# One tile earlier: moving the input loads in the ScalarE queue, and splitting the buffer-free wait of an expert's two weight matrices

## The chip, the cores and the metric

One core of a Trainium2 chip runs the whole program. The metric is the device time of one execution in microseconds (us), the median of several executions.

## What is computed

A block of a hybrid model on 4 × 1024 tokens of width 256, all in float32: a Mamba-2 style state space layer with a gate, then a mixture of experts with 64 experts, each token sent to 6 of them, beside a shared expert. Each half sits between a layer norm before and a layer norm after, with a residual. The change touches only the routed experts:

```python
router_logits = x @ gate_w.T
probs = jax.nn.softmax(router_logits, axis=-1)
topk_w, topk_idx = jax.lax.top_k(probs, K)              # K = 6 of E = 64
topk_w = topk_w / jnp.sum(topk_w, axis=-1, keepdims=True)
combine = jnp.sum(jax.nn.one_hot(topk_idx, E, dtype=x.dtype) * topk_w[..., None], axis=1)
h = jax.nn.silu(jnp.einsum('th,eih->tei', x, experts_w1))   # 256 -> 176
y = jnp.einsum('tei,ehi->teh', h, experts_w2)               # 176 -> 256
routed_out = jnp.einsum('teh,te->th', y, combine)
```

## The kernel before, in words

The program is written engine by engine, each engine's instructions in the order in which the code writes them, with semaphores between the engines. Its stages follow each other: `prepare` and `scan` (the state space layer), `route` and `tables` (router, shared expert, scatter of the normed rows into one region of `x_rows` per expert, and the tables that say which tile of 128 rows belongs to which expert), `experts`, and `combine` (sum of the six results of each token, layer norm, residual).

`experts` (line 1460 on) works through 228 tiles of 128 rows, four to a round of the hardware loop (`WIDE = 4`, 57 rounds), sorted by expert. Up to 64 experts come one after the other, so a weight pair serves some 3.6 tiles. For a tile n the steps are:

- `load_x` (1653, ScalarE's queue): the page number is read from a table into a register, and a DMA brings 128 rows of `x_rows` (256 values, and the row's six experts, targets and weights) into `xe`, one of four buffers.
- `turn` (1545, TensorE): two 128 × 128 transposes into PSUM; `keep_xT` (1605, VectorE) copies them out.
- `pick` (1610, VectorE): two small operations on the loaded row that pick out, by the tile's expert, the row's target and its routing weight; each ends in a read of the accumulator. The second one signals `weight`.
- `up` (1552, TensorE): the product with `w1`; then `tanh` (1658, ScalarE) and `silu` (1628, VectorE).
- `turn_hidden` (1566, TensorE) and `keep_hT` (1663, ScalarE): the hidden tile transposed.
- `down` (1573, TensorE): the product with `w2`; it signals `y`.
- The scaled copy out of PSUM (1684, ScalarE), called `ys` here after its output, which signals `y_kept`; `targets` (1619, VectorE) makes the row numbers, and `scatter` (1525, GpSimd) sends the tile to `y_rows`.

The engines run these steps for several tiles at once. In its iteration n TensorE does turn(n+3), up(n+2), turn_hidden(n+1), down(n); VectorE does keep_xT(n+3), silu(n+2), targets(n), pick(n+3); ScalarE does tanh(n+2), keep_hT(n+1), ys(n), and last load_x(n+6). A load overwrites the buffer of tile n+2, so it waits until that tile has been turned and picked (`turned`, `weight` of n+2). The numbers n+3, n+2 and so on are written out by hand in the loops, and an engine never goes past an instruction of its own that waits.

SyncE's queue loads the weights (`load(e)`, 1508): four buffers (`WB = 4`) hold four experts' pairs. `freed[e]` is the number of tiles up to the end of expert e−4, so `y ≥ freed` says that expert e−4's last `down` is done; a second wait says that all earlier weights have landed. `up` of an expert's tile waits for both matrices of that expert (1558).

Of the kernel before, what the change touches and what calls it, by code (L numbers as in the profile page):

```python
# [39 lines left out]
LEAD = 4  # L40
# [3 lines left out]
def done(n, back=0):  # L44

    return n + 1 + LEAD - back


def wait_alone(eng, sem, value, passed):

    eng.wait_ge(sem, value)
    eng.sem_inc(passed, 1)
# [1402 lines left out]
def experts(nc, once, c, tok, dram, x_rows, y_rows):  # L1460
# [8 lines left out]
    WIDE = 4  # L1469
# [5 lines left out]
    with loop_semaphores(nc, names) as s, ExitStack() as ctx:  # L1475
        def sb(name, shape, dt=F32):
            return ctx.enter_context(nc.sbuf_tensor(name, shape, dt))
# [14 lines left out]
        weight = sb("p5_weight", [128, WIDE, 1])  # L1492
# [10 lines left out]
        def rounds(eng):  # L1503
            return eng.value_load(tok["rounds"][0:1, 0:1], min_val=1, max_val=MAXT // WIDE)

        @block.sync
        def _(sp):
            def load(e):
                freed = sp.value_load(tok["freed"][0:1, bass.ds(e, 1)], min_val=0, max_val=MAXT)
                sp.wait_ge(s["y"], freed + LEAD)  # L1510
                sp.wait_ge(s["w_loaded"], 32 * e + LEAD)
                sp.dma_start(w1[:, bass.ds(e % WB, 1), :].rearrange("p a b -> p (a b)"),
                             dram["w1"][bass.ds(e, 1)].rearrange("a p b -> (a p) b")).then_inc(s["w_loaded"], 16)
                sp.dma_start(w2[:, bass.ds(e % WB, 1), :].rearrange("p a b -> p (a b)"),
                             dram["w2"][bass.ds(e, 1)].rearrange("a p b -> (a p) b")).then_inc(s["w_loaded"], 16)

            with sp.Fori(0, WB) as e:
                load(e)

            with sp.Fori(WB, NE) as e:  # L1520
                load(e)
            sp.wait_ge(s["w_loaded"], 32 * NE + LEAD)
# [128 lines left out]
        @block.scalar  # L1651
        def _(act):
            def load_x(n, q):

                page = act.value_load(tok["page"][0:1, bass.ds(n, 1)], min_val=0, max_val=PAGES * PAGE // 128 - 1)
                act.dma_start(xe[:, q], pages[bass.ds(page, 1)].rearrange("a p r -> (a p) r")).then_inc(s[f"x_loaded{q}"], 16)

            def tanh(n, q):
                act.wait_ge(s["h"], done(n))
                act.wait_ge(s["silu"], done(n, 2))  # L1660
                nc.scalar.activation(th[:, q % 2], ps_h[q % 2][:, 0:EI], ACT.Tanh, scale=0.5).then_inc(s["tanh"], 1)  # L1661

            def keep_hT(n, q):
                act.wait_ge(s["h_turned"], done(n))
                act.wait_ge(s["y"], done(n, 2))
                nc.scalar.activation(hT[:, q % 2], ps_t[q % 2][0:EK, 0:2 * TILE], ACT.Copy).then_inc(s["hT"], 1)  # L1666

            for n in range(WIDE):
                load_x(n, n)
            tanh(0, 0)  # L1670
            for n in range(2):
                act.wait_ge(s["weight"], done(n))
                act.wait_ge(s["turned"], done(n))
                load_x(n + WIDE, n)
            tanh(1, 1)
            keep_hT(0, 0)
            with act.Fori(0, rounds(act)) as it:
                for q in range(WIDE):
                    n = WIDE * it + q
                    tanh(n + 2, (q + 2) % WIDE)  # L1680
                    keep_hT(n + 1, (q + 1) % WIDE)
                    act.wait_ge(s["y"], done(n))
                    act.wait_ge(y_scattered[q], 16 * it + 16)
                    nc.scalar.activation(ys[:, q], ps_y[q % 2][:, 0:H], ACT.Identity, scale=weight[:, q]).then_inc(s["y_kept"], 1)  # L1684
                    act.wait_ge(s["weight"], done(n + 2))
                    act.wait_ge(s["turned"], done(n + 2))
                    load_x(n + 2 + WIDE, (q + 2) % WIDE)
            n_rounds = rounds(act)
            for q in range(WIDE):
                wait_alone(act, s[f"x_loaded{q}"], 16 * n_rounds + 16 + (16 if q < 2 else 0) + LEAD, s["act_passed"])  # L1690
# [226 lines left out]
```

## Time and profile before

| | |
|---|---|
| Device time, median of 3 executions | 1796.13 us (1795.72 to 1798.85) |
| The profiled execution's own time | 1804.54 us |
| Its span, first to last instruction | 1802.7 us |
| Granted TensorE clock, mean of the span | 0.926 of full speed |
| TensorE matmul (PE) busy | 1468.6 us, 81% |
| VectorE (DVE) busy | 1178.7 us, 65% |
| ScalarE (ACT) busy | 789.1 us, 44% |
| GpSimd (POOL) busy | 655.5 us, 36% |
| Expert stage, from the first weight load to the last tile's copy | some 1129 to 1682 us of the span |

How to read it: times are microseconds from the start of the span. PE is TensorE's matmul row and PEld its weight load. Busy time counts compute instructions alone: reading a register from a table, waiting on a semaphore and issuing a DMA take time of an engine's instruction stream but are not "busy". ACTq and SPq rows are such stream instructions of ScalarE and SyncE. "Idle before it, and what ended it" says which engine or DMA released a waiting instruction; "issue" there means that nothing in the profile released it, so the engine's own instruction stream had not yet come to it.

### The profile page before, as it was taken

The page shows a single profiled execution, that of the slowest core. Times are in us where ns is not written, and L with a number is a line of the kernel's source. Part 1 is how long each engine was busy: PE and PEld are TensorE (multiplying, and loading weights), DVE is VectorE, ACT ScalarE, POOL GpSimd, SP SyncE. Part 2 cuts the span into 40 slices and gives each one's busy share as a digit, 9 for nine tenths or more (in the row PEclk, how much of TensorE's full clock was granted, in tenths as well). Part 3 has the DMA queues.
Part 4 walks back from the last instruction along what each step waited for, and adds up shares of the span by engine and source line. Part 5 has one row for each costly group of instructions (what it writes and reads, how often), then busy time and mean ns, then how long its engine had stood idle before and what let it go on. Part 6 is the DMA issues. An engine that isn't in the chain of part 4 may idle for free. (4 is left out here: it accounts for less than half of the span.)

```text
span 1802.7 us, 42551 instructions
## 1 busy us (share of the span) xinstructions
PE 1468.6 (81%) x11754; PEld 1128.5 (63%) x11755; DVE 1178.7 (65%) x4493; ACT 789.1 (44%) x2166; POOL 655.5 (36%) x680
## 2 busy tenths in 40 slices
PE   4759999999999999955867740788888988889797
PEld 3547777777677777733444520677777777777686
DVE  3348998989989889847788852455555555555222
ACT  3536666665666565522323110344444444444111
POOL 5221322223222233202677775344333444443100
PEclk9969999999999899866978875899999999999899
DMA  4122222332223322201232332545445555554585
GB/s 131 46 94 95 93 93 93 118 114 93 93 93 122 110 93 93 94 25 56 87 127 100 109 110 84 166 152 160 154 149 161 155 165 157 159 155 136 205 295 201
DMA packets 103877, 222.55 MB, mean 123 GB/s; under 512 B 18706, under 2 KB 62356, under 8 KB 103828
## 3 DMA queue, kind: packets, MB, share of 16 engines
q1 hardware_dynamic: 47056, 127.15, 21.9%
q0 software_dynamic: 20352, 57.37, 8.4%
q10 hardware_dynamic: 36420, 37.44, 7.7%
q8 instruction: 23, 0.38, 0.1%
q14 instruction: 26, 0.21, 0.0%
HBM read 97.51 MB, written 124.39 MB: 123 GB/s over the span
## 5 line engine op out<-in xcount | busy, mean ns | idle before, releaser
L1529 POOL DMA_INDIRECT y_rows<-p_y,p_to x228 | 218.6, 959 | 329.6 <-ACT p_y L1684 293.6
L1579 PE MATMUL p_y<-p_w,p_hT 88*128 x912 | 235.5, 380 | 0.0
L1561 PE MATMUL p_h<-p_w,p_xT 128*128 x920 | 192.2, 332 | 50.1 <-DVE p_xT L1608 25.8
L1324 POOL DMA_INDIRECT x_rows<-row,scatter_to x192 | 189.4, 986 | 100.0 <-issue 56.5
L1661 ACT ACTIVATE p_th<-p_h 128x176 f32<-128x176 f32 x230 | 72.9, 317 | 331.8 <-PE p_h L1561 318.9
L1632 DVE SCALAR_TENSOR_TENSOR p_h<-p_th,p_h 128x176 f32<-128x176 f32 x230 | 77.7, 338 | 201.5 <-ACT p_th L1661 200.9
L704 POOL TENSOR_TENSOR small<-small,c_minus_half 128x1 f32<-128x1 f32 x32 | 17.6, 550 | 498.5 <-DVE small L823 498.5
L1561 PEld LDWEIGHTS p_h<-p_w,p_xT 128*128 128x128 f32 x920 | 138.6, 191 | 82.6 <-issue 79.1
L640 ACT ACTIVATE xbd<-xdt 32x128 f32<-32x128 f32 x512 | 157.1, 307 | 68.1 <-DVE xdt L770 62.5
L1579 PEld LDWEIGHTS p_y<-p_w,p_hT 88*128 88x128 f32 x912 | 155.4, 190 | 12.5
L724 DVE SCALAR_TENSOR_TENSOR acc<-xw,c_conv_w,acc 128x128 f32<-128x128 f32 x480 | 146.8, 356 | 22.5 <-ACT acc L609 17.9
L698 POOL TENSOR_TENSOR v<-r_dAp,c_until 128x512 f32<-128x512 f32 x128 | 149.1, 1194 | 0.0
L1549 PE MATMUL p_turn<-c_ident,p_xe 128*128 128x128 f32 x462 | 92.3, 281 | 52.1 <-DMA p_xe<-x_rows 51.8
L1684 ACT ACTIVATE p_y<-p_y,p_weight 128x256 f32<-128x256 f32 x228 | 107.9, 473 | 44.5 <-PE p_y L1579 41.0
L500 PE MATMUL ring<-v,c_later 128*128 128x512 f32 x256 | 124.7, 611 | 0.4 <-DVE v L785 0.4
L1608 DVE COPY p_xT<-p_turn 128x256 f32<-128x256 f32 x231 | 97.7, 423 | 31.3 <-PE p_turn L1549 19.0
L1549 PEld LDWEIGHTS p_turn<-c_ident,p_xe 128*128 128x128 f32 x462 | 62.1, 143 | 89.1 <-DMA p_xe<-x_rows 71.1
L785 DVE TENSOR_TENSOR v<-ring,cbm 128x512 f32<-128x512 f32 x128 | 85.7, 689 | 25.6 <-ACT ring L631 21.2
L1734 PE MATMUL p_total<-p_y,c_ident 128*128 128x256 f32 x384 | 89.4, 383 | 0.0
L1571 PE MATMUL p_ht<-c_ident,p_h 128*88 128x128 f32 x458 | 87.9, 274 | 0.0
L1666 ACT ACTIVATE p_hT<-p_ht 88x256 f32<-88x256 f32 x229 | 85.6, 374 | 0.3
L631 ACT ACTIVATE ring<-ring 128x512 f32<-128x512 f32 x128 | 73.8, 609 | 19.7 <-PE ring L500 19.6
(252 smaller groups left out, 3042.4 us busy)
## 6 DMA issues: line engine op xcount, KB each, us to landing
x_rows<-fill SPq DMA_DIRECT2D x128, 479.5 KB, 5.1
p_xe<-x_rows ACTq DMA_DIRECT2D x234, 137.0 KB, 2.2
p_y<-y_rows SPq DMA_DIRECT2D x32, 768.0 KB, 5.6
p_w<-in_w SPq DMA_DIRECT2D x128, 176.0 KB
p_x<-in_x SPq DMA_DIRECT2D x16, 512.0 KB, 3.8
xin<-in_x SPq DMA_DIRECT2D x32, 128.0 KB, 2.1
out<-p_res ACTq DMA_DIRECT2D x8, 512.0 KB, 3.2
y_rows<-p_y,p_to POOLq DMA_INDIRECT x228, 2.4
```

Of the source, the lines that this page charges most:

```text
L500: nc.tensor.matmul(ring[ch % 2][:], c["later"][:], v[:, q, ch].rearrange("p a b -> p (a b)"), start=True, stop=True).then_inc(s[f"d{ch}"], 1)
L640: last = nc.scalar.activation(xbd[CH * h:CH * h + CH, q, ch, :, P * h:P * h + P], src, ACT.Copy)
L698: last = nc.gpsimd.tensor_tensor(v[:, q, ch], dA[:, :, None].to_broadcast([128, HG, CH]), c["until32"][:, None, :].to_broadcast([128, HG, ...
L724: last = nc.vector.scalar_tensor_tensor(acc[:, b], xw[:, q, b, :, k:k + HALF], c["conv_w"][:, b, k:k + 1], acc[:, b], ALU.mult, ALU.add)
L1324: nc.gpsimd.indirect_dma_start(tok["x_rows"], bass.IndirectOffsetOnAxis(ap=tok["scatter_to"][:, r, t, k:k + 1], axis=0), tok["row"][:, r, ...
L1529: pool.indirect_dma_start(y_rows, bass.IndirectOffsetOnAxis(ap=to[:, q], axis=0), ys[:, q], None)\
L1549: last = nc.tensor.transpose(ps_x[q % 2][:, k * TILE:(k + 1) * TILE], xe[:, q, k * 128:(k + 1) * 128], c["ident"][:])
L1561: last = nc.tensor.matmul(ps_h[q % 2][:, 0:EI], xT[:, q % 2, k * TILE:(k + 1) * TILE], w1[:, bass.ds(buffer, 1), k * EI:(k + 1) * EI].rear ...
L1579: last = nc.tensor.matmul(ps_y[q % 2][:, 0:H], hT[:, q % 2, k * TILE:(k + 1) * TILE], w2[:, bass.ds(buffer, 1), k * H:(k + 1) * H].rearran ...
L1608: nc.vector.tensor_copy(xT[:, q % 2], ps_x[q % 2][:, 0:KH * TILE]).then_inc(s["xT"], 1)
L1684: nc.scalar.activation(ys[:, q], ps_y[q % 2][:, 0:H], ACT.Identity, scale=weight[:, q]).then_inc(s["y_kept"], 1)
L1734: last = nc.tensor.matmul(total[g % 4][:, t], c["ident"][:], yg[:, n % WIDE, k, :], start=False, stop=(k == TOPK - 1))
```

## The change

In ScalarE's loop the load of tile n+6, with its two waits, moves from behind ys(n) to the front of the iteration, ahead of tanh(n+2). In SyncE's `load(e)` the first matrix waits on `h` (the tiles whose `up` is done) in place of `y` (the tiles whose `down` is done), and the wait on `y` stands between the two DMAs, for the second matrix.

```diff
         def _(sp):
             def load(e):
                 freed = sp.value_load(tok["freed"][0:1, bass.ds(e, 1)], min_val=0, max_val=MAXT)
-                sp.wait_ge(s["y"], freed + LEAD)
+                sp.wait_ge(s["h"], freed + LEAD)
                 sp.wait_ge(s["w_loaded"], 32 * e + LEAD)
                 sp.dma_start(w1[:, bass.ds(e % WB, 1), :].rearrange("p a b -> p (a b)"),
                              dram["w1"][bass.ds(e, 1)].rearrange("a p b -> (a p) b")).then_inc(s["w_loaded"], 16)
+                sp.wait_ge(s["y"], freed + LEAD)
                 sp.dma_start(w2[:, bass.ds(e % WB, 1), :].rearrange("p a b -> p (a b)"),
                              dram["w2"][bass.ds(e, 1)].rearrange("a p b -> (a p) b")).then_inc(s["w_loaded"], 16)
...
                 for q in range(WIDE):
                     n = WIDE * it + q
+                    act.wait_ge(s["weight"], done(n + 2))
+                    act.wait_ge(s["turned"], done(n + 2))
+                    load_x(n + 2 + WIDE, (q + 2) % WIDE)
                     tanh(n + 2, (q + 2) % WIDE)
                     keep_hT(n + 1, (q + 1) % WIDE)
                     act.wait_ge(s["y"], done(n))
                     act.wait_ge(y_scattered[q], 16 * it + 16)
                     nc.scalar.activation(ys[:, q], ps_y[q % 2][:, 0:H], ACT.Identity, scale=weight[:, q]).then_inc(s["y_kept"], 1)
-                    act.wait_ge(s["weight"], done(n + 2))
-                    act.wait_ge(s["turned"], done(n + 2))
-                    load_x(n + 2 + WIDE, (q + 2) % WIDE)
```

How ScalarE's instructions stand in the loop of `experts` before (p_th is the output of tanh, p_hT that of keep_hT, p_y that of ys, p_xe the buffer of the input load; the ISA and REGISTER_ALU rows set registers), from one tile's ys(n) to the tanh of the next iteration, tanh(n+3):

```order
L1684 ACTIVATE p_y<-p_y,p_weight 128x256
L1655 ISA
L1655 TENSOR_LOAD page
L1655 ISA x2
L1656 ISA
L1656 DMA p_xe<-x_rows 128x274
L1659 REGISTER_ALU
L1661 ACTIVATE p_th<-p_h 128x176
```

And after the change, from ys(n) to the next tanh, which is still tanh(n+3); lines are one higher here, those of the moved statements differ:

```order
L1688 ACTIVATE p_y<-p_y,p_weight 128x256
L1681 REGISTER_ALU
L1656 ISA
L1656 TENSOR_LOAD page
L1656 ISA x2
L1657 ISA
L1657 DMA p_xe<-x_rows 128x274
L1662 ACTIVATE p_th<-p_h 128x176
```

The kinds stand in the same cycle of load, tanh, keep_hT, ys. What moved is the tile: between ys(n) and tanh(n+3) stood load_x(n+6), and now stands load_x(n+7) with the waits on tile n+3's `weight` and `turned`. The register operation that stood between the DMA and the tanh now stands ahead of the load's waits.

VectorE's order is the same before and after; one iteration of it after the change (keep_xT, silu, the two operations of targets, the two of pick):

```order
L1609 COPY p_xT<-p_turn 128x256
L1633 SCALAR_TENSOR_TENSOR p_h<-p_th,p_h 128x176
L1623 SCALAR_TENSOR_TENSOR p_blank<-p_targetf,c_blank 128x1
L1627 SCALAR_TENSOR_TENSOR p_to<-p_blank,p_targetf 128x1
L1615 ISA
L1615 SCALAR_TENSOR_TENSOR p_picked,p_targetf<-p_xe,expert 128x6
L1617 SCALAR_TENSOR_TENSOR p_picked,p_weight<-p_xe,expert 128x6
```

Nothing moved here: pick(n+3), the last row, stands behind silu(n+2) as before.

## Rows read from the trace of the kernel before

**Rows 1.** Busy time by stretch, expert stage: length, then each engine, clock, DMA share, GB/s.

```profile
1139.40:1678.60 539.20, 479.55 (x2728) 392.91 (x2729) 297.72 (x1817) 238.79 (x682) 216.69 (x226) 1.00 0.51 155
```

**Rows 2.** One line's instructions, L1561 (`up`): duration min/median/max ns, first and last start.

```profile
L1561 PEld LDWEIGHTS p_h<-p_w,p_xT x920: 186/190/338, 1134.3 to 1678.4; 128*128 128x128 f32 x184
```

**Rows 3.** Who waited for whom, 1150 to 1690 us: total us, times, longest.

```profile
PEld p_h L1561 <- issue: 74.4, 124, 1.2
PEld p_turn L1549 <- DMA p_xe<-x_rows: 30.1, 50, 1.0
PE p_h L1561 <- DVE p_xT L1608: 24.9, 33, 0.9
PE p_turn L1549 <- DMA p_xe<-x_rows: 11.4, 30, 0.6
PE p_h L1561 <- DMA p_w<-in_w: 1.9, 5, 0.7
```

**Rows 4.** Timeline of a late input load: start us, us, engine, line, op [idle before].

```profile
1389.36 0.36 ACTq L1656 DMA_DIRECT2D p_xe<-x_rows  x1
...
1392.85 0.44 PE L1549 MATMUL p_turn<-c_ident,p_xe 128*128 128x128 f32 x2
...
1393.98 0.60 PEld L1561 LDWEIGHTS p_h<-p_w,p_xT 128*128 128x128 f32 x4 [0.94 <-issue]
```

**Rows 5.** Timeline of tiles that nothing delays, all three engines.

```profile
1441.87 0.38 PE L1549 MATMUL p_turn<-c_ident,p_xe 128*128 128x128 f32 x2
...
1442.08 0.47 ACT L1684 ACTIVATE p_y<-p_y,p_weight 128x256 f32<-128x256 f32 x1
...
1442.88 0.35 ACTq L1656 DMA_DIRECT2D p_xe<-x_rows  x1
...
1443.39 0.32 ACT L1661 ACTIVATE p_th<-p_h 128x176 f32<-128x176 f32 x1 [0.84 <-PE p_h L1561]
...
1443.60 0.37 ACT L1666 ACTIVATE p_hT<-p_ht 88x256 f32<-88x256 f32 x1
1443.74 0.34 DVE L1632 SCALAR_TENSOR_TENSOR p_h<-p_th,p_h 128x176 f32<-128x176 f32 x1 [0.65 <-ACT p_th L1661]
1443.78 0.38 PE L1549 MATMUL p_turn<-c_ident,p_xe 128*128 128x128 f32 x2
1443.98 0.47 ACT L1684 ACTIVATE p_y<-p_y,p_weight 128x256 f32<-128x256 f32 x1
...
1444.30 0.23 DVE L1614 SCALAR_TENSOR_TENSOR p_picked<-p_xe,expert 128x6 f32<-128x6 f32 x1
...
1444.59 0.08 DVE L1616 DVE_READ_ACCUMULATOR p_picked<-p_xe,expert 128x1 f32 x1
```

**Rows 6.** Timeline of one tile in four, tanh to the end of pick.

```profile
1408.27 0.32 ACT L1661 ACTIVATE p_th<-p_h 128x176 f32<-128x176 f32 x1 [1.18 <-PE p_h L1561]
...
1409.78 0.08 DVE L1616 DVE_READ_ACCUMULATOR p_picked<-p_xe,expert 128x1 f32 x1
```

**Rows 7.** One line's stream instructions, L1659: the register operation ahead of tanh.

```profile
L1659 ACTq ALU_OP  x171: 35/35/35, 1142.7 to 1679.0; - x171
```

**Rows 8.** What SyncE's queue waited for, 1150 to 1690 us.

```profile
SPq L1511 <- PE p_y L1579: 350.3, 59, 7.6
```

**Rows 9.** Timeline of TensorE at the lower clock, one tile.

```profile
1347.89 0.63 PE L1571 MATMUL p_ht<-c_ident,p_h 128*88 128x128 f32 x2
1348.32 1.91 PE L1579 MATMUL p_y<-p_w,p_hT 88*128 x4
1350.03 0.63 PE L1549 MATMUL p_turn<-c_ident,p_xe 128*128 128x128 f32 x2
1350.45 0.90 PE L1561 MATMUL p_h<-p_w,p_xT 128*128 x4
```

**Rows 10.** Busy time by stretch, as rows 1: a hundred us of `route` and the low-clock tile.

```profile
900.00:1000.00 100.00, 68.34 (x256) 44.36 (x254) 87.61 (x458) 28.55 (x78) 78.31 (x79) 0.83 0.33 114
1347.40:1350.60 3.20, 3.20 (x12) 2.59 (x11) 0.90 (x7) 1.03 (x3) 0.00 (x0) 0.50 0.11 44
```

## The prediction

> **What bounds the kernel now.** I read four views, in this order. The busy time by stretch comes first, since the change touches one stage only. In the expert stage TensorE is busy 479.6 of 539.2 us, 89%, at the full granted clock, and no other engine reaches 60% [rows 1]. So TensorE is near to being the limit, but not quite there: the 230 `up` products start between 1134.3 and 1678.4 us, which is 544.1 / 229 = 2.376 us from one tile to the next [rows 2], while in tiles that nothing delays TensorE goes from one `turn` to the next in 1443.78 − 1441.87 = 1.91 us [rows 5]. Some 0.47 us of each tile, 107 us in all, is therefore waiting.
>
> The waits say for what. `turn` waits for its input rows, and `up` behind it finds TensorE's instruction stream not ready ("issue") in 124 cases [rows 3]. One place in the timeline shows how these belong together: a load is issued at 1389.36, its `turn` three tiles later starts only at 1392.85, 3.49 us after, and `up` at 1393.98, because the stream stood at the late `turn` and had still to read `up`'s expert from the table; 0.94 us of weight-load idle follows [rows 4]. A load is issued behind ys(n), and its `turn` stands three iterations on; ys(n), load, `turn`, `down`, ys(n+3) is a round trip that three tiles share. It comes too late for a 1.91 us tile. Weights are nothing beside it: TensorE waited on them 5 times, 1.9 us in all [rows 3].
>
> **The change, part by part.**
>
> *The weights.* SyncE's queue is almost always standing at the `y` wait: 350.3 us in 59 waits, about 5.9 us for an expert [rows 8]. Under the change w1 goes out some two tiles earlier, at `h`, and w2 where it went before. `up` needs both, so the later one still decides. Only SyncE's next weight load is queued behind the new wait. The gain is between 0 and the 1.9 us of rows 3, a loss could come only through one more wait instruction per expert; I take 0. The cover is the lead of four experts; without it the same 1.9 us would show.
>
> *The input load.* The load of tile n+6 goes out one iteration earlier. Taken alone that gives the round trip a fourth tile, and late loads should vanish: that is the gain. But the two waits move with it, and one of them is now ahead of where the data can be. The order listing shows it: on ScalarE, tanh(n+1), keep_hT(n), ys(n−1), then the wait for `weight` of n+2, the load, tanh(n+2). On VectorE, silu(n+1), targets(n−1), pick(n+2). And silu(n+1) needs tanh(n+1). So every tile now runs through one closed chain that no buffer shortens:
>
> tanh(n+1) → silu(n+1) → targets → pick(n+2) → load_x(n+6) → tanh(n+2).
>
> Before, the load in that place was of the tile whose pick stood ahead of silu(n+1); it had long been done. The chain's links, from undisturbed tiles:
>
> - tanh to the end of pick's second read. Tanh starts at 1443.39, the read ends at 1444.59 + 0.08: 1.28 us [rows 5]. In one tile of four, where VectorE begins a round of its loop and computes the values of its waits, it is 1409.78 + 0.08 − 1408.27 = 1.59 us [rows 6]. Mean (3 × 1.28 + 1.59) / 4 = 1.36 us. VectorE does nothing else in between, so this is latency, not contention.
> - The load's stream and the next tanh. No row shows it behind a wait for pick. The nearest is a tile in which nothing is waited for: ys(n) starts at 1442.08, the DMA issue at 1442.88 and the tanh at 1443.39, 1.31 us [rows 5]. ScalarE's stream goes on as soon as ys has started, so these 1.31 us are the register read, the assertion, the issue of 0.35 us and the tanh's wait. One register operation of 0.035 us [rows 7], with the dispatch around it some 0.07, leaves the place between issue and tanh in three tiles of four: 1.24 to 1.31, I take 1.26.
> - Signal from engine to engine. Tanh's end to silu's start is 1443.74 − 1443.71 = 0.03 us [rows 5]; the two waits cost about as much once here, or nothing if the 1.31 already holds it. I take 0.02.
>
> The new period is 1.36 + 1.26 + 0.02 = 2.64 us. Everything else fits inside: TensorE needs 1.91. ScalarE's own keep_hT and ys start 0.21 and 0.59 us after tanh (1443.60 and 1443.98 against 1443.39) [rows 5], so at 0.59 its stream reaches the wait, and it stands there for some 0.7 us a tile until pick is done. The branch of its loop falls into that time too. Behind the waiting instruction are the load, tanh(n+2), keep_hT(n+1) and ys(n); TensorE's turn_hidden(n+2) waits for that tanh by way of silu, GpSimd's scatter for that ys. The loads themselves are then four tiles ahead, some 10 us, against the 3.49 us of the late one, and delay nothing.
>
> *Sum.* 229 tiles × (2.64 − 2.376) = 60 us more, 0 for the weights. The profiled execution took 1804.54 us, of which 1802.7 are span; the changed one under the same conditions would take 1864.5. The median of the runs is 8.4 us lower, so 1856.5 there. If those 8.4 us lie in late loads, which the new chain does not feel, it is nearer 1864; I say 1857. Bounds of the period: with the extra 0.31 us of each fourth tile hidden, and 1.24 and 0 for the others, 1.28 + 1.24 = 2.52, which gives 229 × 0.144 = 33 us, 1829. With 1.31, 0.05 for the signals and the 8.4 us, 1.36 + 1.36 = 2.72 or 79 + 8, 1883.
>
> **The rivals.**
>
> *The chain is not closed, and the loads' gain is kept.* If `weight` of n+2 is there when ScalarE comes to it, its cycle is that of the undisturbed tile, ys to ys in 1443.98 − 1442.08 = 1.90 us [rows 5], as long as TensorE's. The stage then runs at 1.91 and loses its 107 us: 1689. The deciding point is whether pick's signal comes within 0.59 us of the tanh ahead of it. For it: late loads are the largest wait of the stage [rows 3, 4]. Against it: the measured 1.28 and 1.59 us, and VectorE's unchanged order. The Trainium skill speaks for this rival: its main page, Trainium Kernel Development and Optimization, says under Best Practices to double-buffer and overlap DMA with compute, and an earlier prefetch is more of just that; in this trace the loads do come late, and by that rule alone the time would be the 1689.
>
> *No measurable change.* The wait's cost and the loads' gain balance only if the chain is 2.376 us long, 0.26 less than the sum. That needs the whole register read and part of the issue to run ahead of the wait; the code puts the wait first. 1796, give or take 3. The case that the weights alone matter ends here too.
>
> *The clock falls.* At 2.64 us TensorE would be busy 1.91 / 2.64 = 72% of the stage. In `route`, busy 68% of a hundred microseconds, the clock granted was 0.83 on average [rows 10]; in the expert stage, at 89%, it was 1.00 [rows 1]. At the lower level of 1.2 GHz (clock 0.50 in the stretch of rows 10) the starts of turn_hidden, `down`, `turn` and `up` lie 0.43, 1.71 and 0.42 us apart [rows 9], 2.56 us without `up` itself, so a tile takes about twice the 1.91, 3.8 us. Were the clock low half of the time, a tile would take (1.91 + 3.8) / 2 = 2.86 us if TensorE then binds, 229 × 0.48 = 110 more than before: 1906. Short dips would hide in the 0.7 us that TensorE has to spare in each tile. The Trainium skill's page TensorE: Matmul & The Clock Gate, section "A second HAM failure mode: psum-queue depth-cycling", tells of a kernel whose short idles between groups of matmuls kept its clock going up and down. This stage has such idles in most tiles already and holds 1.00, so the trace so far speaks against it here.
>
> **How the numbers follow.** Chances: the closed chain at full clock 0.84, the clock 0.08, the open chain with its gain 0.05, no change 0.03. A measurement of this kernel can tell about 0.2%, 3.6 us, from no change. Faster 0.05, same 0.03, slower 0.92. The range runs from 1829, the chain's lower bound, to 1885, its upper bound and part of the clock's case; that leaves out the open chain, no change and most of the clock, 0.16, and some misses in the chain.
>
> **What would show it.** Right: `up` to `up` near 2.64 us with little scatter; "ScalarE tanh waits for `p_picked`" in nearly every tile, some 0.7 us of idle behind ys each; waits of TensorE on `p_xe` gone; a gap before turn_hidden, released by silu; one tile in four longer by 0.3; TensorE busy near 73% at clock 1.00; w1 issued some two tiles ahead of w2. Wrong: `turn` still waiting on its input, a period of 2.0, or low-clock stretches in the stage.

## The result, and the profile after

The changed kernel took 1856.87 us (median of 4 runs, 1853.87 to 1860.68) against 1795.93 for the kernel before: 1.0338 times as long, 95% interval 1.031 to 1.0366. The forecast was 1857, with a range from 1829 to 1885.

The profiled execution took 1860.68 us, 1858.8 of them span. First the line that answers to [rows 2], the `up` products of the changed kernel (duration min/median/max in ns, first and last start):

```profile
L1562 PEld LDWEIGHTS p_h<-p_w,p_xT x920: 186/190/338, 1135.5 to 1733.5; 128*128 128x128 f32 x184
```

598.0 / 229 = 2.611 us a tile, against 2.376 before: 229 × 0.235 = 54 us, the loss within the stage. The busy time by stretch, as in [rows 1] (length, then PE, PEld, DVE, ACT, POOL, granted clock, DMA share, GB/s):

```profile
1140.50:1733.70 593.20, 536.12 (x2729) 393.17 (x2728) 293.15 (x1810) 213.79 (x681) 216.62 (x226) 1.00 0.50 141
```

The clock stayed at its upper level. TensorE reads as 90% busy, as before, although a tile takes longer: the same 2728 or 2729 matmuls count as 536.12 us of busy time and counted as 479.55 [rows 1]. The profile's durations of matmuls overlap (in the tile from 1441.87 us on of the kernel before they are 0.38 + 0.76 + 0.38 + 1.03 = 2.55 us within 1.91 us); where the pieces stand apart, as now, they fill the gaps on paper. Here this share doesn't tell the stage that TensorE nearly bounds from the one that it doesn't.

Who waited for whom, 1150 to 1760 us (total us, times, longest), to be held against [rows 3]:

```profile
POOL y_rows L1530 <- DVE p_to L1627: 368.0, 221, 4.2
ACT p_th L1662 <- issue: 287.6, 170, 2.0
DVE p_h L1633 <- ACT p_th L1662: 259.8, 225, 1.2
ACT p_th L1662 <- PE p_turn L1550: 88.0, 55, 1.7
PEld p_h L1562 <- issue: 78.6, 224, 0.8
PEld p_ht L1572 <- DVE p_h L1633: 70.9, 168, 0.7
PE p_h L1562 <- DMA p_w<-in_w: 19.8, 40, 0.6
```

The kernel before, 1150 to 1690 us, had for tanh and silu:

```profile
ACT p_th L1661 <- PE p_h L1561: 239.2, 209, 2.6
DVE p_h L1632 <- ACT p_th L1661: 196.9, 219, 2.0
```

No wait of TensorE on `p_xe` is left: the loads are in time. In its place ScalarE stands idle ahead of tanh for 376 us in 225 gaps (170 + 55), none of it put down to `up`, as nearly all was before; silu's wait for tanh has grown from 197 to 260 us, and a wait of TensorE's `turn_hidden` for silu, 168 times, is new. The releasers named for tanh are not to be trusted: what ScalarE waits for, pick's signal, ends at a register operation ahead of the load, and the view looks at the tanh behind it. The timeline shows it better, two tiles of the changed kernel:

```profile
1440.71 0.32 ACT L1662 ACTIVATE p_th<-p_h 128x176 f32<-128x176 f32 x1 [1.56 <-issue]
1440.92 0.37 ACT L1667 ACTIVATE p_hT<-p_ht 88x256 f32<-88x256 f32 x1
1441.06 0.34 DVE L1633 SCALAR_TENSOR_TENSOR p_h<-p_th,p_h 128x176 f32<-128x176 f32 x1 [1.23 <-ACT p_th L1662]
1441.18 0.47 ACT L1688 ACTIVATE p_y<-p_y,p_weight 128x256 f32<-128x256 f32 x1
...
1441.91 0.09 DVE L1617 DVE_READ_ACCUMULATOR p_picked<-p_xe,expert 128x1 f32 x1
...
1442.76 0.35 ACTq L1657 DMA_DIRECT2D p_xe<-x_rows  x1
...
1443.21 0.32 ACT L1662 ACTIVATE p_th<-p_h 128x176 f32<-128x176 f32 x1 [1.56 <-issue]
...
1443.56 0.71 PE L1562 MATMUL p_h<-p_w,p_xT 128*128 x3 [0.51 <-DMA p_w<-in_w]
```

This is the closed chain: tanh at 1440.71, pick read out at 1442.00 (1.29 later), load issued at 1442.76, next tanh at 1443.21, 1.21 behind pick's end; 2.50 us in all. The ScalarE stream reaches its wait soon after ys has started at 1441.18 and stands there until 1442.00; the load's first register operation is in the trace at 1442.03. It is so throughout: for the four tiles of a round, medians in the trace, tanh to pick's end is 1.29 us three times and 1.59 once, pick's end to the next tanh 1.21, 1.22, 1.25 and 1.31; the mean of these sums is 2.61 us, the whole period.

SyncE's queue, against the one wait of [rows 8]:

```profile
SPq L1515 <- PE p_y L1580: 287.2, 59, 6.2
SPq L1511 <- PE p_h L1562: 56.8, 29, 2.4
SPq L1512 <- DMA p_w<-in_w: 38.9, 30, 1.9
```

The split works as written: the long wait now stands ahead of w2 (L1515), and w1 goes out at `h` or when the pair before has landed. The "`p_h` waits for `p_w`" of 19.8 us above is no late matrix: at 1443.56 it stands for the register reads ahead of `up`, and part of a later expert's matrix had just landed.

### The profile page after: what moved, and what is told of

It is laid out like the page before. It is cut to its first block and busy times, and to the rows that moved or that the text cites. A ratio compares the mean times of both kernels' runs of the same rounds, so it can differ in the third digit from the quotient of the medians.

```text
span 1858.8 us, 42494 instructions
## 1 busy us (share of the span) xinstructions
PE 1526.2 (82%) x11754; PEld 1128.9 (61%) x11755; DVE 1175.6 (63%) x4493; ACT 764.4 (41%) x2166; POOL 655.6 (35%) x680
## 5 line engine op out<-in xcount | busy, mean ns | idle before, releaser
L1580 PE MATMUL p_y<-p_w,p_hT 88*128 x912 | 249.0, 395 | 0.0
L1562 PE MATMUL p_h<-p_w,p_xT 128*128 x920 | 199.0, 339 | 32.3 <-DMA p_w<-in_w 22.1
L1572 PE MATMUL p_ht<-c_ident,p_h 128*88 128x128 f32 x458 | 94.2, 287 | 27.3 <-DVE p_h L1633 22.5
L1550 PEld LDWEIGHTS p_turn<-c_ident,p_xe 128*128 128x128 f32 x462 | 66.1, 143 | 62.9 <-DMA p_xe<-x_rows 40.2
L1572 PEld LDWEIGHTS p_ht<-c_ident,p_h 128*88 128x88 f32 x458 | 42.6, 123 | 73.6 <-DVE p_h L1633 72.0
```

The source lines that it names most:

```text
L1550: last = nc.tensor.transpose(ps_x[q % 2][:, k * TILE:(k + 1) * TILE], xe[:, q, k * 128:(k + 1) * 128], c["ident"][:])
L1562: last = nc.tensor.matmul(ps_h[q % 2][:, 0:EI], xT[:, q % 2, k * TILE:(k + 1) * TILE], w1[:, bass.ds(buffer, 1), k * EI:(k + 1) * EI].rear ...
L1572: last = nc.tensor.transpose(ps_t[q % 2][0:EK, k * TILE:(k + 1) * TILE], hh[:, q % 2, k * EK:(k + 1) * EK], c["ident"][:])
L1580: last = nc.tensor.matmul(ps_y[q % 2][:, 0:H], hT[:, q % 2, k * TILE:(k + 1) * TILE], w2[:, bass.ds(buffer, 1), k * H:(k + 1) * H].rearran ...
```

## The experiments

Ratios are against the kernel before, run beside each on the same chip, with the 95% interval.

**e1: the load alone.** The changed kernel without the split wait:

```diff
-                sp.wait_ge(s["h"], freed + LEAD)
+                sp.wait_ge(s["y"], freed + LEAD)
...
-                sp.wait_ge(s["y"], freed + LEAD)
                 sp.dma_start(w2[:, bass.ds(e % WB, 1), :].rearrange("p a b -> p (a b)"),
```

> The input load is moved as in the change; the weights wait as before. Theory A (the closed chain tanh, silu, targets, pick, load, tanh sets 2.61 us a tile): all of the loss is here, 1857 us give or take 4. Rival C (the split wait of the weights is at fault): 1796.

1858.38 us, 1.0323 (1.030 to 1.0346). The whole loss comes from the load's move.

**e2: the weights alone.** The kernel before with the SyncE part of the change:

```diff
-                sp.wait_ge(s["y"], freed + LEAD)
+                sp.wait_ge(s["h"], freed + LEAD)
...
+                sp.wait_ge(s["y"], freed + LEAD)
                 sp.dma_start(w2[:, bass.ds(e % WB, 1), :].rearrange("p a b -> p (a b)"),
```

> The weights wait as in the change; the input load stands where it stood before. Theory A: nothing to be gained or lost, 1796 us give or take 4. Rival C: 1857.

1760.4 us, 0.9777 (0.9751 to 0.9802). Both theories missed: the split wait alone gains about 38 us. Its `up` products:

```profile
L1562 PEld LDWEIGHTS p_h<-p_w,p_xT x920: 186/190/338, 1134.4 to 1634.4; 128*128 128x128 f32 x184
```

500.0 / 229 = 2.183 us a tile. The kernel before shows what was missed. Its timeline around a weight pair (SPq issues w1 at L1512 and w2 at L1514):

```profile
1406.93 0.36 SPq L1512 DMA_DIRECT2D p_w<-in_w  x1
1407.41 0.35 ACTq L1656 DMA_DIRECT2D p_xe<-x_rows  x1
1407.48 0.36 SPq L1514 DMA_DIRECT2D p_w<-in_w  x1
...
1410.86 0.44 PE L1549 MATMUL p_turn<-c_ident,p_xe 128*128 128x128 f32 x2
...
1412.00 0.19 PEld L1561 LDWEIGHTS p_h<-p_w,p_xT 128*128 128x128 f32 x1 [0.94 <-issue]
```

The input load at 1407.41 falls between the two matrices, and its `turn` starts 3.45 us later; the 0.94 us of idle is the same pattern as in [rows 4], whose late load at 1389.36 also stood between a w1 (1388.88) and a w2 (1389.43). Counted over 1155 to 1660 us, for the loads whose landing the trace can tell: 45 issued 0.5 to 4 us ahead of a w1 landed after 2.13 us on average, 41 issued from 0.5 ahead to 1.5 behind it after 3.3 us. The late loads were the ones that shared their time with a weight pair. The DMA packets, which the trace has for every load, agree: over 1155 to 1600 us the last packet ended 2.7 us after the issue for the 53 loads issued up to 1 us behind a w1, and 1.8 us after it for the 53 issued 1 to 4 us ahead of one. Issue to landing (min/median/max us) between 1150 and 1600 us, again where the trace can tell it, before:

```profile
DMA to landing us min/median/max: 2.0/2.2/3.8
```

and with the split wait alone:

```profile
DMA to landing us min/median/max: 2.0/2.3/2.8
```

TensorE's waits on `p_xe`, 41.5 us before [rows 3], are gone in this run. Its idle time ahead of `up` that the view calls "issue" is not: 50.5 us in 145 gaps remain of 74.4 in 124.

**e11: w2 later, nothing earlier.** This separates "apart" from "earlier". The kernel before, w1 where it was, w2 one tile later (not for the first four experts):

```diff
+                if later:
+                    sp.wait_ge(s["y"], freed + LEAD + later)
                 sp.dma_start(w2[:, bass.ds(e % WB, 1), :].rearrange("p a b -> p (a b)"),
...
             with sp.Fori(WB, NE) as e:
-                load(e)
+                load(e, 1)
```

> The kernel before, with w1 where it was and w2 one tile later, so that the two stand apart but neither is loaded earlier. Theory E (it is the burst of both that delays the input loads): most of the gain of the split wait, 1760 to 1775 us. Rival F (the gain of the split wait comes from w1 being earlier): 1796 or more.

1755.19 us, 0.9754 (0.9738 to 0.977), with input loads that land as in e2:

```profile
DMA to landing us min/median/max: 2.0/2.2/2.8
```

Making one matrix later gains as much as making the other earlier. In e11 the loads issued up to 1 us behind a w1 end their last packet after 1.95 us, in place of the 2.7 us before. So it is the burst of two that delayed the input loads.

**e3: pick ahead of silu.** The whole change, and on VectorE:

```diff
                 dve.wait_ge(s["y_kept"], done(n, WIDE))
+                dve.wait_ge(s["targets"], done(n, WIDE))
...
                     keep_xT(n + 3, (q + 3) % WIDE)
+                    pick(n + 3, (q + 3) % WIDE)
                     silu(n + 2, (q + 2) % WIDE)
                     targets(n, q, it)
-                    pick(n + 3, (q + 3) % WIDE)
```

> The whole change, and on VectorE pick(n+3) stands ahead of silu(n+2), with a wait that keeps it behind the targets whose buffer it overwrites. Theory A: the chain is open, the load finds its weight there, and a tile takes what TensorE and ScalarE need, 1.91 to 2.05 us, so 1857 - 229 x (2.61 - 1.95) = 1706, 1690 to 1725. Rival B (some 1.1 us of load stream ahead of each tanh are what costs, whatever VectorE does): 1857.

1731.73 us, 0.9615 (0.9586 to 0.9643), a little above the expected 1690 to 1725. Another place for two of VectorE's operations takes away the whole loss and brings out the gain that was hidden under it:

```profile
L1562 PEld LDWEIGHTS p_h<-p_w,p_xT x920: 186/190/338, 1134.2 to 1612.1; 128*128 128x128 f32 x184
```

477.9 / 229 = 2.087 us a tile. One tile shows that the chain is open, the end of its pick, its load's issue and its tanh:

```profile
1440.49 0.08 DVE L1618 DVE_READ_ACCUMULATOR p_picked<-p_xe,expert 128x1 f32 x1
...
1442.67 0.35 ACTq L1658 DMA_DIRECT2D p_xe<-x_rows  x1
...
1443.12 0.32 ACT L1663 ACTIVATE p_th<-p_h 128x176 f32<-128x176 f32 x1 [1.07 <-DVE p_picked L1618]
```

Pick is done 2.10 us ahead of the load, against 0.76 in the changed kernel, so the load no longer waits for it. The view still names pick's signal for tanh, as the last one that came; it was long there. The load's stream ahead of each tanh, which is still there, is not what cost; rival B falls.

**e4: the same order of VectorE, the load where it stood.** The kernel before with the edit of e3:

```diff
                     keep_xT(n + 3, (q + 3) % WIDE)
+                    pick(n + 3, (q + 3) % WIDE)
                     silu(n + 2, (q + 2) % WIDE)
                     targets(n, q, it)
-                    pick(n + 3, (q + 3) % WIDE)
```

> The kernel before with VectorE's pick ahead of silu as in the run beside it, the load where it stood. Theory A: the wait for pick was long satisfied there, the round trip of a load is still shared by three tiles, 1796 us give or take 6. Rival D (VectorE's order is what gains, not the load's place): near 1706.

1796.62 us, 0.9994 (0.9971 to 1.0018): no difference. VectorE's order matters only with the load's new place.

**e5: targets behind pick.** A dose: it shortens the chain by one known piece. In the changed kernel, with the same wait in pick as e3:

```diff
                     silu(n + 2, (q + 2) % WIDE)
-                    targets(n, q, it)
                     pick(n + 3, (q + 3) % WIDE)
+                    targets(n, q, it)
```

> The whole change, and on VectorE the two operations of targets stand behind pick in place of ahead of it. Theory A (the closed chain is a sum of latencies): the chain loses 0.31 us in each tile, the distance from the first of targets to pick, so 1857 - 229 x 0.31 = 1786 us, 1775 to 1805. Rival B (the stream of the load ahead of tanh costs, whatever VectorE does): 1857.

1782.57 us, 0.9903 (0.9876 to 0.993). One tile in its timeline:

```profile
1441.61 0.32 ACT L1663 ACTIVATE p_th<-p_h 128x176 f32<-128x176 f32 x1 [1.25 <-issue]
...
1442.50 0.09 DVE L1618 DVE_READ_ACCUMULATOR p_picked<-p_xe,expert 128x1 f32 x1
...
1443.35 0.35 ACTq L1658 DMA_DIRECT2D p_xe<-x_rows  x1
1443.80 0.32 ACT L1663 ACTIVATE p_th<-p_h 128x176 f32<-128x176 f32 x1 [1.25 <-issue]
```

Tanh to pick's end is 1442.59 − 1441.61 = 0.98 us, 0.31 less than after the change; pick's end to the next tanh is 1.21 as there. The 2.50 us became 2.19; over the stage the period fell from 2.611 to 2.289 us, and the run is 74 us shorter where 229 × 0.31 = 71 were taken off.

**e6: the page number read early.** Another piece, at the chain's other end:

```diff
+                    page = page_of(n + 2 + WIDE)
                     act.wait_ge(s["weight"], done(n + 2))
                     act.wait_ge(s["turned"], done(n + 2))
-                    load_x(n + 2 + WIDE, (q + 2) % WIDE)
+                    fetch_x(page, (q + 2) % WIDE)
```

(`page_of` and `fetch_x` are the two statements of `load_x`.)

> The whole change, with the page number read from its table ahead of the load's waits and not behind them. Theory A: the read, its register operations and the assertion, 0.60 us by the changed kernel's trace, leave the chain and run while ScalarE waits; 2.61 - 0.60 = 2.01 us a tile, near TensorE's and ScalarE's own 1.9 to 2.1, so 1857 - 229 x 0.56 = 1729, 1715 to 1745. Rival B (ScalarE's whole stream is what costs, wherever it stands): 1857.

1735.49 us, 0.9652 (0.9631 to 0.9674). In its timeline:

```profile
1440.72 0.32 ACT L1666 ACTIVATE p_th<-p_h 128x176 f32<-128x176 f32 x1 [0.97 <-DVE p_picked L1617]
...
1441.93 0.08 DVE L1617 DVE_READ_ACCUMULATOR p_picked<-p_xe,expert 128x1 f32 x1
1442.17 0.34 ACTq L1661 DMA_DIRECT2D p_xe<-x_rows  x1
1442.61 0.32 ACT L1666 ACTIVATE p_th<-p_h 128x176 f32<-128x176 f32 x1 [0.94 <-PE p_h L1562]
```

Pick's end to tanh fell from 1.21 to 0.60 us. The view puts the second tanh down to its own `up`, but tanh follows the load's issue by 0.44 us here as elsewhere, and the load goes out 0.16 us behind pick's end, as it does in three tiles of four in this trace. So the chain still runs there, at 1.29 + 0.60 = 1.89 us, no more than the 1.91 of an undisturbed tile. Over the stage a tile takes 2.094 us.

**e10: e3 with the weights in one burst,** that is, e3 and e1's edit of SyncE's queue:

```diff
-                sp.wait_ge(s["h"], freed + LEAD)
+                sp.wait_ge(s["y"], freed + LEAD)
...
-                sp.wait_ge(s["y"], freed + LEAD)
```

> The load moved and pick ahead of silu as in the fastest run so far, but an expert's two matrices loaded together behind one wait, as in the kernel before. Theory E (the weights in one burst slow the input loads that share their time, to 3.3 us from 2.1; a load that is four tiles ahead can bear that): 1732 us give or take 8, no different from the split one. Rival F (the earlier w1 itself is needed in time): 1765 or more.

1734.79 us, 0.9627 (0.9602 to 0.9653), as e3. Its input loads are slower than those of the kernel before, over the same 1150 to 1600 us:

```profile
DMA to landing us min/median/max: 2.0/2.2/4.4
```

and nobody waits for them. With the load four tiles ahead the split wait has nothing left to give. The two parts of the change are two cures for one ailment.

**e9: both cures of the chain,** e3's order and e6's early read:

```diff
+                    page = page_of(n + 2 + WIDE)
                     act.wait_ge(s["weight"], done(n + 2))
...
+                    pick(n + 3, (q + 3) % WIDE)
                     silu(n + 2, (q + 2) % WIDE)
                     targets(n, q, it)
-                    pick(n + 3, (q + 3) % WIDE)
```

> The whole change with both cures at once, pick ahead of silu and the page read ahead of the waits. Theory A: each cure alone has opened or shortened the chain until something else binds (2.08 and 2.09 us a tile), so both together give no more: 1733 us give or take 8. Rival G (what was left of the chain still binds in each): 1715 or less.

1734.1 us, 0.9634 (0.9594 to 0.9673), no better than either. What was left of the chain is not the floor.

**e8: the load behind keep_hT.** The changed kernel, VectorE as it was, with the load and its waits between keep_hT(n+1) and ys(n):

```diff
-                    act.wait_ge(s["weight"], done(n + 2))
-                    act.wait_ge(s["turned"], done(n + 2))
-                    load_x(n + 2 + WIDE, (q + 2) % WIDE)
                     tanh(n + 2, (q + 2) % WIDE)
                     keep_hT(n + 1, (q + 1) % WIDE)
+                    act.wait_ge(s["weight"], done(n + 2))
+                    act.wait_ge(s["turned"], done(n + 2))
+                    load_x(n + 2 + WIDE, (q + 2) % WIDE)
```

> The whole change, but the load with its waits stands behind tanh(n+2) and keep_hT(n+1), ahead of ys(n); VectorE as it was. Theory A: the next tanh is already past when ScalarE waits for pick, so the chain is open, and the load still goes out ahead of the wait for y: 1735 us give or take 12. Rival B (any place of the load ahead of ys costs): 1800 or more.

1754.95 us, 0.974 (0.9706 to 0.9773), between the two expectations. The chain is open, but the run is some 20 us longer than e3; ys now stands behind the load's stream of over a microsecond. That this is the 20 us was not tried.

## Why the prediction was right, and where it was not

- *The closed chain* is what decided. It was summed as 2.64 us and measured as 2.611. Tanh to pick was right: 1.29 and 1.59 us, mean 1.36. From pick's end to the next tanh 1.26 + 0.02 was taken; it measured 1.25 on average, and that is the 0.03 us of difference. e3 opens the chain and the loss is gone. e5 takes 0.31 us out of it and the period falls by 0.32; e6 takes out 0.61 and it falls by 0.52, to 2.09, near the 2.07 to 2.09 of the open chains in e3, e9 and e10.
- *The hit to 0.1 us* is luck. The profiled execution was forecast at 1864.5 and took 1860.68; the median was to lie 8.4 us below it and lay 3.8 below. The two misses, about 4 us each, cancelled.
- *The weights.* Their term was 0, with a gain of at most 1.9 us, "without it the same 1.9 us would show". For the change as a whole 0 holds (e1 equals it), but for another reason than the one given, and the bound was wrong: alone, the split gains 38 us (e2). The step that failed was bounding the matrices' cost by TensorE's wait on them [rows 3]. That row counts late weights; it can't show weights that make another transfer late. The late loads of [rows 4] were read as too long a round trip alone. The trip was longer, 3.3 in place of 2.13 us, when a pair of matrices was under way.
- *So the 60 us were a net figure with a hidden part.* The change gives the loads a fourth tile and takes the burst apart, worth 38 us (e2, with the load where it stood) and 64 us (e10, with the chain open) when each comes alone, and no more than 67 together (e3). The closed chain lost all of it and 61 more.
- *The open chain* was priced at 1689, with 1.91 us a tile. Opened by e3 it took 1731.73, 2.087 a tile: 1.91 is an undisturbed tile inside a round of the hardware loop, and a round of four has dearer ones. The trace of the kernel before had it already: its medians from `up` to `up` over the four tiles of a round are 1.90, 1.90, 2.35 and 2.17 us, mean 2.08, and 1796 − 229 × (2.376 − 2.08) would have been 1728. In e9 they are 1.90, 1.93, 2.29 and 2.07. At the round's turn ScalarE goes from ys to the next tanh in 1.67 us in place of 1.31 (e9), and tanh to pick takes 1.59 in place of 1.29 (the kernel before); which engine's turn holds the stage at 2.09 was not tried. The gaps of `up` [rows 3], put down to late loads, also come in part from elsewhere: two thirds of them remain when the loads are in time (e2). The rule of the Trainium skill named there (Trainium Kernel Development and Optimization, Best Practices: double-buffer, overlap DMA with compute) did hold once VectorE's order let it.
- *The clock* did not fall: 1.00 in the stage, with an idle gap ahead of `up` in nearly every tile (224). What the Trainium skill's page TensorE: Matmul & The Clock Gate, section "A second HAM failure mode: psum-queue depth-cycling", tells of short idles did not come about here. TensorE's 73% busy was wrong, 90% was read; the forecast divided starts by starts, the profile adds durations that overlap in a full tile.
- *Signs in the waits.* Those of TensorE on `p_xe` went, silu releases `turn_hidden`, and w2 goes out a median of 4.8 us, not quite two tiles, behind w1, as said. One tile in four was longer by 0.4 us, not 0.3 (2.90 from tanh to tanh against 2.50 to 2.54). Tanh was not shown as waiting for `p_picked`; the view put it down to "issue" and `p_turn`.

## What to carry to other kernels

When an instruction moves ahead in one engine's order, its waits move too: follow each back to its producer's order, and if that leads to an instruction of the same engine from the tile just before, the sum of the latencies around the ring is a floor of the new period that more buffers do not lower. Price the alternative by a whole round of the loop, not by its fastest tile. Such a ring can be opened where its signal is made (here pick ahead of silu, 0.9615 of the time before) or shortened by reading the load's address ahead of the wait (0.9652); both together gave no more (0.9634). And a transfer that nobody waits for can still cost: look at what else is under way when another is late.

## What the runs showed of the hardware

- A 137 KB input load landed after 2.13 us when no weights were near and after 3.3 us beside a burst of two matrices (176 KB each, issued 0.55 us apart), with the DMA engines at 51% over the stage. With the two 1.7 us apart or more it took at most 2.8 in e2 and e11; in the changed kernel, where they stand 3.4 us or more apart, one took 3.1, so the burst is not all that can slow a load. These are the loads whose landing the trace can tell.
- A load whose address comes from a table cost ScalarE's stream 1.21 to 1.31 us from the end of its wait to the next activation. About half is the read of the address and what belongs to it: reading it early took 0.61 us off (e6).
